# Plain fp32 products on re-laid arrays in a conditional residual kernel

## What was changed

The arrays are laid out by `kernel()` on the host: x comes with T on the partitions, weight in chunk order, the spread matrices, y, and the bias in one array `front`, and two of the four mask chunks come already spread. TensorE's transposes, the splits into high and low parts, and the copies of spread masks go. The product has the raw weights as its stationary operand, read with a step of 32 words, and x as the moving one, so o is on the output's partitions, and the bias is a per-partition scalar, added by ScalarE for one half and by VectorE for the other. All loads but the first weight chunk, and all stores, are issued by SyncE. Four PSUM slots take the products in turn, and the warming matmuls become eight instead of two.

```diff
-        w_raw = sb("w_raw", [P, RUNS, B, RT])
-        w_hi = sb("w_hi", [P, WS, 2, KC * O], F32R)
-        w_lo = sb("w_lo", [P, WS, 2, KC * O], F32R)
+        w_raw = sb("w_raw", [P, KC * O, B])
         @block.sync
+            sp.dma_start(first[:], front).then_inc(front_loaded, 16)
             for c in range(1, CHUNKS):
+                sp.dma_start(weights[:, c, :], weight[c]).then_inc(chunk_loaded[c - 1], 16)
+                if c >= BY_SPREAD:
+                    sp.dma_start(out_ring[:, c, :], mask[c - BY_SPREAD]).then_inc(chunk_loaded[c - 1], 16)
+            for i in range(XS):
                 load_pair(i)
+            for i in range(PAIRS - 1):
+                if i + XS < PAIRS:
+                    sp.wait_ge(products_ready, HO * (i + 1))
+                    load_pair(i + XS)
+                sp.wait_ge(evacuated[0], i + 1)
+                sp.wait_ge(evacuated[1], i + 1)
+                sp.dma_start(out[i], out_ring[:, i % OS, :]).then_inc(stored[i % OS], 16)
+            store_half(PAIRS - 1, 0)
+            store_half(PAIRS - 1, 1)
         @block.gpsimd
+            for c in range(BY_SPREAD, CHUNKS):
+                pool.wait_ge(chunk_loaded[c - 1], 32)
+                nc.gpsimd.tensor_tensor(weights[:, c, :], weights[:, c, :], out_ring[:, c, :],
+                                        ALU.mult).then_inc(masked_by_pool, 1)
         @block.tensor
             def spread_masks():
+                pe.wait_ge(front_loaded, 16)
+                for c in range(BY_SPREAD):
+                    for i in range(TILES):
+                        rows = slice(i * ROWS, (i + 1) * ROWS)
+                        last = nc.tensor.matmul(masks[:, i, c, :],
+                                                first[rows, AT_SPREAD + c * P:AT_SPREAD + (c + 1) * P],
+                                                first[rows, 0:T], start=True, stop=True)
             def multiply_pair(i):
+                pe.wait_ge(x_loaded[i % XS], 16 * (i // XS + 1))
+                if i >= SLOTS:
+                    pe.wait_ge(evacuated[0], i - SLOTS + 1)
+                    pe.wait_ge(evacuated[1], i - SLOTS + 1)
+                for h in range(HO):
+                    for b in range(2):
                         for k in range(KC):
-                            nc.tensor.matmul(dst, high, wh, start=(k == 0), stop=False)
-                            nc.tensor.matmul(dst, high, wl, start=False, stop=False)
-                            last = nc.tensor.matmul(dst, low, wh, start=False, stop=(k == KC - 1))
+                            last = nc.tensor.matmul(slots[:, i % SLOTS, h * HALF + b * N:h * HALF + (b + 1) * N],
+                                                    w_raw[:, k * O + h * P:k * O + (h + 1) * P, 2 * i + b],
+                                                    x_ring[:, i % XS, (k * 2 + b) * N:(k * 2 + b + 1) * N],
+                                                    start=(k == 0), stop=(k == KC - 1))
+                    last.then_inc(products_ready, 1)
+            pe.wait_ge(zeroed, 1)
             for _ in range(WARM):
-                nc.tensor.matmul(slots[:, 0, 0:P], ident[:], ident[:], start=True, stop=True)
+                nc.tensor.matmul(slots[:, 0, 0:P], zeros[:], zeros[:], start=True, stop=True)
             spread_masks()
             for u in range(UNITS):
                 weigh_unit(u)
-            transpose_pair(0)
-            transpose_pair(1)
-            multiply_pair(0)
-            transpose_pair(2)
-            transpose_pair(3)
-            for i in range(1, PAIRS):
+            for i in range(PAIRS):
                 multiply_pair(i)
-                if i + 3 < PAIRS:
-                    transpose_pair(i + 3)
         @block.scalar
+            for h in range(2):
+                cols = slice(h * HALF, (h + 1) * HALF)
+                act.dma_start(weights[:, 0, cols], weight[0, :, cols]).then_inc(first_loaded[h], 16)
+            def finish(i):
+                act.wait_ge(products_ready, HO * i + 1)
+                nc.scalar.activation(out_ring[:, i % OS, 0:HALF], slots[:, i % SLOTS, 0:HALF], ACT.Identity,
+                                     bias=bias(0)).then_inc(evacuated[0], 1)
         @block.vector
             for h in range(2):
                 dve.wait_ge(first_loaded[h], 16)
+                cols = weights[:, 0, h * HALF:(h + 1) * HALF].rearrange("p (q t) -> p q t", t=T)
+                nc.vector.tensor_tensor(cols, cols, masks[:, 2 * h:2 * h + 2, 0, :], ALU.mult).then_inc(masked_by_dve, 1)
+            dve.wait_ge(chunk_loaded[0], 16)
+            cols = weights[:, 1, :].rearrange("p (q t) -> p q t", t=T)
+            nc.vector.tensor_tensor(cols, cols, masks[:, :, 1, :], ALU.mult).then_inc(masked_by_dve, 1)
+            def finish(i):
+                nc.vector.tensor_scalar(out_ring[:, i % OS, HALF:PAIR], slots[:, i % SLOTS, HALF:PAIR], bias(1), None,
+                                        ALU.add).then_inc(evacuated[1], 1)
 def kernel(**inputs):
+    x_in = x.reshape(PAIRS, 2, N, KC, P).transpose(0, 4, 3, 1, 2).reshape(PAIRS, P, PAIR)
+    weight_in = weight.reshape(G, CHUNKS, TILES, QU, RT, T).transpose(1, 2, 4, 0, 3, 5).reshape(CHUNKS, P, PAIR)
...
+    return np.ascontiguousarray(got.transpose(0, 3, 4, 2, 1).reshape(B, N, O))
```

More of the change, by code:

```diff
@@ L7 @@
 F32 = mybir.dt.float32
-F32R = mybir.dt.float32r
 BF16 = mybir.dt.bfloat16
@@ L17, with conditional_residual @@
 ROWS = P // TILES
+RT = ROWS // G
+R = TILES * RT
+QU = 4
+KC = T // P
+HO = O // P
+SPAN = R * QU
+CHUNKS = O // SPAN
+UNITS = CHUNKS * KC
+PAIRS = B // 2
+PAIR = 2 * N * KC
+HALF = PAIR // 2
+BY_SPREAD = 2
 XS = 8
 OS = 4
[L20 to L46, removed]
+SLOTS = 4
+WARM = 8
+AT_SPREAD = T
+AT_Y = AT_SPREAD + BY_SPREAD * P
+AT_BIAS = AT_Y + B * RT
+FRONT = AT_BIAS + HO
+def conditional_residual(nc, x, front, weight, mask, out):
+    assert QU * T == PAIR and O == N == T and QU * B * RT == BANK and R * BY_SPREAD == ROWS
+    assert SPAN * 2 == P and QU * RT * 2 == ROWS and KC == HO == BY_SPREAD == 2 and TILES == QU
     with ExitStack() as ctx:
@@ L56, in sem, with bias @@
             return ctx.enter_context(nc.semaphore(name))
-        w_raw = sb("w_raw", [P, RUNS, B, RT])
-        w_hi = sb("w_hi", [P, WS, 2, KC * O], F32R)
-        w_lo = sb("w_lo", [P, WS, 2, KC * O], F32R)
+        w_raw = sb("w_raw", [P, KC * O, B])
         weights = sb("weights", [P, CHUNKS, PAIR])
-        mask_rows = sb("mask_rows", [P, 2 * T])
-        y = sb("y", [P, B, RT])
+        first = sb("first", [P, FRONT])
         x_ring = sb("x_ring", [P, XS, PAIR])
         out_ring = sb("out_ring", [P, OS, PAIR])
[L72 to L75, removed]
+        zeros = sb("zeros", [P, P])
         ident = sb("ident", [P, P])
-        spread = sb("spread", [P, 2, R, G])
         one_at = sb("one_at", [P, SPAN + P], BF16)
-        one_of = sb("one_of", [P, QU, B, RT], BF16)
+        one_of = sb("one_of", [P, QU * RT, B], BF16)
         firsts = sb("firsts", [P, ROWS])
[L81 to L98, removed]
+        slots = psum("slots", [P, SLOTS, PAIR])
+        masks = slots[:, 2:4, :].rearrange("p s f -> p (s f)").rearrange("p (q c t) -> p q c t", q=QU, c=BY_SPREAD)
+        y = first[:, AT_Y:AT_Y + B * RT]
+        def bias(h):
+            return first[:, AT_BIAS + h:AT_BIAS + h + 1]
+        front_loaded = sem("front_loaded")
+        zeroed = sem("zeroed")
         ident_zeroed = sem("ident_zeroed")
@@ L119, in conditional_residual @@
         raw_by_dve = sem("raw_by_dve")
-        w_hi_ready = sem("w_hi_ready")
-        w_lo_first = sem("w_lo_first")
-        w_lo_ready = sem("w_lo_ready")
         x_loaded = [sem(f"x_loaded{s}") for s in range(XS)]
         stored = [sem(f"stored{s}") for s in range(OS)]
-        transposed = sem("transposed")
-        xt_hi_ready = sem("xt_hi_ready")
-        xt_lo_ready = sem("xt_lo_ready")
         products_ready = sem("products_ready")
-        half_ready = sem("half_ready")
-        half_done = sem("half_done")
-        evacuated = sem("evacuated")
+        evacuated = [sem(f"evacuated{h}") for h in range(HO)]
         block = ctx.enter_context(nc.Block())
-        HALF = PAIR // 2
         def raw_slot(u, s):
[L139 to L145, removed]
+            at = 2 * ((u % KC) * CHUNKS + u // KC) + s
+            return w_raw[:].rearrange("p m b -> p (m b)")[:, at * PAIR:(at + 1) * PAIR]
         @block.sync
@@ L149, in load_pair, with store_half @@
             def load_pair(i):
[L150 to L156, removed]
-            for c in range(1, CHUNKS):
[L158 to L162, removed]
-                load_pair(i)
-            for i in range(XS, PAIRS):
-                sp.wait_ge(transposed, i - XS + 1)
-                load_pair(i)
+                sp.dma_start(x_ring[:, i % XS, :], x[i]).then_inc(x_loaded[i % XS], 16)
+            def store_half(i, h):
+                sp.wait_ge(evacuated[h], i + 1)
```

(172 more changed lines are left out.)

70 lines of the change are left out of this document (6 added, 64 removed).

## What the kernel has to compute

```python
def reference(x, cond_8, L0_cond_weight, L0_cond_mask, L0_cond_bias):
    masked_w = weight * mask[None, :, :]               # weight (G, O, T), mask (O, T)
    w_bot = jnp.einsum('bg,got->bot', y, masked_w)     # y = cond_8 (B, G)
    return x + jnp.einsum('bnt,bot->bno', x, w_bot) + bias
```

## Baseline

| | |
|---|---|
| time, median of 2 runs | 93.86 us (93.07 to 94.65) |
| profiled execution: its own time, and its span | 93.63 us, 91.8 us |
| busy: PE, PEld (weight load) | 77.6 us (85%), 73.0 us (80%) |
| busy: DVE (VectorE), ACT (ScalarE), POOL (GpSimd) | 56.3, 42.5, 41.0 us |
| DMA | 19.39 MB, mean 211 GB/s |

### Profiler output for the unedited kernel

How to read it: one execution, slowest core, us unless ns; L and a number is a source line. 1 busy time by engine, 2 the same in 40 slices (tenths; PEclk the granted TensorE clock), 3 DMA queues, 4 the chain that set the end, 5 groups by cost and what they waited for, 6 DMA issues and landing times.

```text
span 91.8 us, 1875 instructions
## 1 busy us (share of the span) xinstructions
PE 77.6 (85%) x805; PEld 73.0 (80%) x805; DVE 56.3 (61%) x52; ACT 42.5 (46%) x43; POOL 41.0 (45%) x26
## 2 busy tenths in 40 slices
PE   0596293996981899999999999999999999999950
PEld 0450292975960899999999999999999999999940
DVE  0503759399969547865766567655676576755550
ACT  4003544177589609274382652835628447260000
POOL 5300072400000693848549476494674855947000
PEclk9999965599999999999999999999999999999997
DMA  2999999999207606989989996325144162350674
GB/s 33 289 233 228 227 283 381 387 385 388 92 0 249 208 7 161 355 270 330 215 307 273 268 324 238 151 91 225 49 183 186 46 228 95 144 227 2 228 275 182
DMA packets 9784, 19.39 MB, mean 211 GB/s; under 512 B 688, under 2 KB 816, under 8 KB 9776
## 3 DMA queue, kind: packets, MB, share of 16 engines
q1 hardware_dynamic: 5264, 10.62, 39.5%
q10 hardware_dynamic: 4512, 8.65, 25.2%
HBM read 10.88 MB, written 8.39 MB: 210 GB/s over the span
## 4 chain that ended last, share of the span: by engine, by line
PE 79%; DVE 8%; issue 4%; ACT 3%; DMA 2%
PE slots L303 17%; PE slots L305 17%; PE slots L304 17%; PE slots L224 15%; PE slots L279 7%; PE slots L234 4%; DVE w_raw L450 3%; DMA cond_rows<-in_cond 2%; ACT out_ring L365 2%; DVE weights L422 2%; PE slots L273 2%; DVE xt_lo L429 1%; PE slots L316 1%; DVE w_lo L456 1%; ACT xt_hi L342 1%
## 5 line engine op out<-in xcount | busy, mean ns | idle before, releaser
L206 POOL TENSOR_TENSOR w_lo<-w_raw,w_hi 128x1024 fp32r<-128x1024 f32 x15 | 35.7, 2381 | 30.7 <-ACT w_hi L354 30.7
L303 PE MATMUL slots<-w_hi,xt_hi 128*128 128x256 f32 x128 | 37.3, 291 | 2.3 <-DVE w_lo L456 2.3
L305 PE MATMUL slots<-w_hi,xt_lo 128*128 128x256 f32 x128 | 36.1, 282 | 0.0
L304 PE MATMUL slots<-w_lo,xt_hi 128*128 128x256 f32 x128 | 36.1, 282 | 0.0
L342 ACT CAST xt_hi<-slots 128x1024 fp32r<-128x1024 f32 x16 | 16.1, 1016 | 24.3 <-PE slots L224 24.3
L440 DVE TENSOR_TENSOR out_ring<-slots,bias_wide 128x1024 f32<-128x1024 f32 (+1 forms) x17 | 19.8, 1162 | 12.3 <-PE slots L305 12.3
L303 PEld LDWEIGHTS slots<-w_hi,xt_hi 128*128 128x128 f32 x128 | 24.4, 191 | 2.5 <-issue 2.5
L429 DVE TENSOR_TENSOR xt_lo<-slots,xt_hi 128x1024 fp32r<-128x1024 f32 x16 | 19.5, 1224 | 9.9 <-ACT xt_hi L342 9.9
L304 PEld LDWEIGHTS slots<-w_lo,xt_hi 128*128 128x128 f32 x128 | 24.5, 191 | 0.0
L305 PEld LDWEIGHTS slots<-w_hi,xt_lo 128*128 128x128 f32 x128 | 24.4, 191 | 0.0
L224 PE MATMUL slots<-ident,x_ring 128*128 128x128 f32 x128 | 16.5, 273 | 0.3 <-DVE w_raw L450 0.2
(11 more groups left out here) (25 smaller groups left out, 19.0 us busy)
## 6 DMA issues: line engine op xcount, KB each, us to landing
x_ring<-in_x SPq DMA_DIRECT2D x16, 512.0 KB, 8.9
out<-out_ring ACTq DMA_DIRECT2D x15, 512.0 KB, 3.2
weights<-in_L_cond_weight SPq DMA_DIRECT2D x3, 512.0 KB, 8.9
weights<-in_L_cond_weight SPq DMA_DIRECT2D x2, 256.0 KB, 4.4
out<-out_ring ACTq DMA_DIRECT2D x2, 256.0 KB, 2.3
mask_rows<-in_L_cond_mask ACTq DMA_DIRECT2D x1, 256.0 KB, 2.9
bias_rows<-in_L_cond_bias SPq DMA_DIRECT2D x1, 128.0 KB, 10.9
cond_rows<-in_cond SPq DMA_DIRECT2D x1, 1.0 KB, 2.1
```

The costliest lines, as they stand in the source:

```text
L206: nc.gpsimd.tensor_tensor(low, raw, high.bitcast(F32), ALU.subtract).then_inc(w_lo_ready, 1)
L303: nc.tensor.matmul(dst, high, wh, start=(k == 0), stop=False)
L304: nc.tensor.matmul(dst, high, wl, start=False, stop=False)
L305: last = nc.tensor.matmul(dst, low, wh, start=False, stop=(k == KC - 1))
```

## On the chip

The edit saved 9.8% of the run time.

The kernel takes 83.89 us (median; 82.91 to 86.76) beside 94.61 us before, in runs taken together. The ratio is 0.902, 95% interval 0.896 to 0.907.

The account below looks back on a forecast made before the run. The prediction took TensorE to bound the kernel where the change acts: 21 us ahead of the pairs, 61 us of pairs and 3.2 us of tail make 85 us of span, plus 1.8 us gives 87 us, between 81 and 96.

Parts of the forecast that it names:

- the gain lies ahead of the pairs: Before the first product: no mask copies (1.92 us), spreading 3.81 to about 1.9 us, weighing from near 8 us, no fill.
- Eight plain fp32 products cost about what 24 split ones and eight transposes cost: In the pairs: 16 records of 0.24 us make 3.8 us a pair, beside 3.74 us before.
- 61 us: All 16 pairs of batches at 3.8 us each, about what the pairs cost before.
- 21 us ahead: Ahead of the pairs: weighing starts near 8 us and its eight units end at about 21 us.
- 3.2 us of tail: After the last product: the tail stays about 3.2 us.
- 1.8 us between span and time: Added to the 85 us of span to give the time of 87 us.
- The fill of splits and transposes goes: Between weighing and pairs: the fill that put the first product at 30.2 us is gone.
- The copies of spread masks leave the path: Ahead of weighing: three copies (1.92 us) go and spreading halves to about 1.9 us; weighing starts near 8 us, not 11.
- the eight units, no longer held by VectorE's mask products: In the weighing: units of 1.2 to 1.6 us end at about 21 us, held perhaps by GpSimd's two products.
- A stationary operand read with a step of 32 words might load too slowly to hide: Slower case in the pairs: at 0.31 us a record or more, pairs take 79 us, time about 105 us; slower 0.15.

## Afterwards

### Why the prediction was right

The kernel went from 94.6 to 83.9 us, a ratio of 0.902. The prediction was 87 us, between 81 and 96, and faster; the main cause is as it said, that the gain lies ahead of the pairs and not in them. Of the 9.7 us by which the span shrank, 8.9 us lie before the first product of the pairs (21.30 us instead of 30.21 us), 0.9 us in the pairs. Of the 8.9 us, 5.2 us are the earlier start of unit 2, the third of the eight weighing units (10.41 us instead of 15.63 us), and 3.3 us are the missing fill between the weighing and the pairs.

- *Eight plain fp32 products cost about what 24 split ones and eight transposes cost.* Right, and the term that was mis-sized. Each product is two records, taken as 0.24 us each, twice a split product; they measured 0.223 us, so a pair takes 3.57 us instead of 3.74 us, and the pairs 57.5 us where 61 us were forecast. That is the whole miss of 3 us; the other terms (21 us ahead, 3.2 us of tail, 1.8 us between span and time) measured 21.3, 3.3 and 1.8 us. The Trainium skill ("FP8 and Floating Point Precision", TensorE Precision Notes) counts four passes for true fp32. The trace agrees: two records of 0.223 us against one split product of 0.12 us are 3.7 to 1.
- *The fill of splits and transposes goes.* Right. From the end of the last weighing record to the first product it is 1.42 us instead of 4.76 us. With only the copies and subtractions of one first split put back it was 4.62 us, the first product came 3.46 us later, and the time was 88.2 to 88.8 us. In the profiled execution, of 89.9 us, another 2.5 us were lost in the pairs with the granted clock at 0.51 for 6 us, after TensorE had stood idle for 4.6 us. The kernel before did not pay this part: its transposes ran inside the fill, and its clock was 1.00 there.
- *The copies of spread masks leave the path, so the weighing starts at 8 us instead of 11 us; the eight units, no longer held by VectorE's mask products, take 1.2 to 1.6 us each and end at about 21 us.* The start came at 7.05 us, sooner than forecast. What followed is not as forecast: unit 1 still waits until VectorE has its mask product with the second chunk, at 9.18 us, and the units take 1.7 us each (7.05 to 20.93 us with their copies). That the 21 us came out is in part luck, an early start and longer units. What counts is when VectorE has that product: 9.2 us after, 15.5 us before, where it stood behind a copy of masks and a copy of the first unit. With two copies of masks and twice the spreading put back, the first weighing product came 2.3 us later, unit 2 began 1.4 us later (11.79 us), and the time was 84.1 us, the same; with VectorE's order put back as well, unit 2 began 2.7 us later (13.14 us) and the time was 85.1 to 85.4 us. These times hide something: in both profiles TensorE lacks a stand of 1.00 us that the kernel after has in the middle of unit 5 (at 15.42 us), waiting for nothing that its profile shows. Beside the profile of the run that changed only how the pairs read their weights, which has the same front without the stand, the first product of the pairs came 1.1 and 2.4 us later.
- *What is not put back by experiment.* The order and the copies account for 2.7 of the 5.2 us by which unit 2 starts sooner. The other 2.5 us were not tried alone. The traces put them at or before VectorE's product: the kernel before took 3.81 us to spread as many columns as took 2.17 us in the run with the order put back, so its first unit began at 11.00 us and not at 9.00 us, and VectorE's product itself took 1.80 us and not 1.46 us. Behind the start of unit 2 little is to be found: to the end of the weighing it is 9.82 us before and 9.48 us after, although the kernel before had a granted clock of 0.58 from 15.6 to 19.4 us and a mask product of VectorE between two unit copies (1.22 us at 20.5 us).
- *A stationary operand read with a step of 32 words might load too slowly to hide (0.31 us a record, 105 us).* The mechanism exists, the size is a tenth of that. Read contiguously, the load took 190 ns instead of 309 ns and a pair 3.45 us instead of 3.57 us: 2.0 us over all pairs, 0.008 us a record, from one execution. The Trainium skill ("SBUF — State Buffer", Specifications (TRN2)) says that lines are 16 bytes long and that each step to a new one pays. The trace agrees in direction, with these two durations.

Whether plain products were needed for the gain was not foreseen, and they were not. With the new layout and the split products put back the kernel took 83.0 us, the same within the intervals. That version had its first product at 24.57 us, 3.3 us later, and its pairs took 52.95 us instead of 57.50 us. It lost much of what its shorter products could have won: GpSimd's low parts went from 2.38 to 3.33 us and set a pace of 3.32 us a pair where its products fill 2.9 us, and the idle fill was followed by 6 us at half clock. So what pays is the rest of the change, the layout that takes the transposes away and the shorter front; plain fp32 gives a kernel as fast with a quarter of the work on VectorE and GpSimd together (31.1 us busy beside 121.8 us with the splits).

Open: what warming with eight matmuls instead of two is worth (84.9 to 85.1 us with two, but the intervals overlap), why spreading the masks went at two paces (1.15 to 1.25 us in some profiles that warm eight times, 1.82 and 1.88 us in others), and why TensorE stood for 1.00 us in the middle of a unit at 15.42 us, which three of the six experiments do not show. The kernel before has such a stand too, 0.79 us at 22.21 us.

### What to carry to other kernels

Price plain fp32 against split products from a row in which TensorE is at its settled pace, and add to the split side the fill and the engines that do the splitting; here a pair took 3.57 us plain, 3.74 us split with its transposes, and 3.32 us split without them, held by GpSimd, and most of the gain was ahead of the pairs. An earlier start of a stage is worth only what the next wait lets through: look for the second unit's wait before counting the first unit's gain. And an idle fill ahead of TensorE's main stage can cost twice, once as the wait and once in the clock granted afterwards.

### What the runs showed of the hardware

- A load of 128x128 fp32 weights took 309 ns with a step of 32 words and 190 ns contiguous; behind products of 256 columns in two records, 0.008 us of it a record were not hidden.
- A subtraction of 128x1024 on GpSimd took 2.38 us while VectorE read one operand from PSUM, and 3.33 us while VectorE's subtraction had both operands in SBUF, which itself went from 1.22 to 1.98 us. In the run in which VectorE's product with the second chunk read copied masks the same shows once: with both operands in SBUF, that product took 1.46 us instead of 1.21 us, and the GpSimd product that overlapped it 3.10 us instead of 2.35 us. The Trainium skill ("SBUF — State Buffer", SBUF: two separate sides) says that the two engines share a pair of ports, held by one for a whole instruction when VectorE has two SBUF inputs. The longer durations on both engines agree with it; how the two take turns these means do not tell.
- After TensorE had been idle from 20.1 to 24.8 us, its granted clock was 0.51, the lower level, over 24.5 to 30.5 us, and 1.00 after that; with the split products put back it was the same (idle to 24.57 us, 0.51 over the same stretch). After 1.4 us of idle ahead of the pairs it stayed at 1.00 in the kernel after, but was 0.58 over 21 to 24.5 us in the profile with the mask copies put back, where TensorE was idle as long. So the long idle is not the only occasion of a fall.
